# Macaron block on one core: q and k of the first batch made in the last feed-forward chunk, three banks for the maxima, another order at the beginning

**Profiler page.** The page is one execution under the profiler, slowest core; times in us unless marked ns, Lnnn a source line. Parts: engine busy times, 40 slices in busy tenths (PEclk is TensorE's granted clock), DMA queues, the critical chain, the costliest instruction groups (busy, mean ns, idle before and its releaser), DMA issues. The chain is left out here.

```text
span 635.0 us, 18003 instructions
## 1 busy us (share of the span) xinstructions
PE 583.0 (92%) x6596; PEld 501.6 (79%) x6596; DVE 472.9 (74%) x944; ACT 334.7 (53%) x590; POOL 261.2 (41%) x450
## 2 busy tenths in 40 slices
PE   1799999999479999999999999999888799999997
PEld 1688888888457888888888888888665588888886
DVE  4967777776568887978878888887664477777764
ACT  2444444444224776666676656775555444444442
POOL 5774444442635354354434435334111333333320
PEclk9979999999868999999999999999999899999999
DMA  8420000000485775556564657565600000000001
GB/s 273 144 80 1 0 0 0 0 1 1 108 249 153 201 201 146 158 152 198 161 173 134 171 161 198 153 174 145 187 5 2 1 33 33 33 33 33 33 33 34
DMA packets 71140, 63.42 MB, mean 100 GB/s; under 512 B 4130, under 2 KB 64322, under 8 KB 71106
## 3 DMA queue, kind: packets, MB, share of 16 engines
q1 hardware_dynamic: 69922, 62.81, 34.1%
q10 hardware_dynamic: 1184, 0.14, 0.2%
HBM read 33.03 MB, written 29.36 MB: 98 GB/s over the span
## 5 line engine op out<-in xcount | busy, mean ns | idle before, releaser
L662 DVE TENSOR_REDUCE mx<-bank 128x2 f32<-128x512 f32 (+1 forms) x192 | 124.2, 688 | 34.7 <-PE bank L847 34.4
L410 PE MATMUL bank<-w2q,g_hi 128*128 128x256 f32 x512 | 125.5, 286 | 3.1 <-DVE g_lo L309 2.7
L366 ACT ACTIVATE g<-bank,b1c 128x512 f32<-128x512 f32 x128 | 88.3, 690 | 67.9 <-PE bank L405 64.6
L410 PE MATMUL bank<-w2q,g_lo 128*128 128x256 f32 x512 | 123.6, 282 | 0.0
L776 ACT ACTIVATE probs<-bank 128x512 f32<-128x512 f32 x192 | 111.9, 597 | 16.6 <-PE bank L847 9.2
L410 PEld LDWEIGHTS bank<-w2q,g_hi 128*128 128x128 f32 x512 | 97.8, 191 | 4.8 <-issue 1.8
L410 PEld LDWEIGHTS bank<-w2q,g_lo 128*128 128x128 f32 x512 | 97.8, 191 | 0.7
L309 DVE TENSOR_TENSOR g_lo<-g,g_hi 128x512 fp32r<-128x512 f32 x128 | 86.1, 703 | 3.6
L405 PE MATMUL bank<-xt_hi,w1q 128*128 128x512 f32 x256 | 81.7, 401 | 1.5 <-PEq L516 1.5
L405 PE MATMUL bank<-xt_lo,w1q 128*128 128x512 f32 x256 | 81.3, 399 | 0.0
L847 PE MATMUL bank<-k,q 99*64 99x128 bf16 (+1 forms) x1024 | 76.0, 249 | 0.0
(11 more groups left out here) (117 smaller groups left out, 1161.4 us busy)
## 6 DMA issues: line engine op xcount, KB each, us to landing
qk_slots<-parts SPq DMA_DIRECT2D x32, 384.0 KB, 3.7
q<-qk_slots SPq DMA_DIRECT2D x32, 384.0 KB, 3.9
k<-qk_slots SPq DMA_DIRECT2D x32, 384.0 KB, 4.8
qk_slots<-parts SPq DMA_DIRECT2D x32, 256.0 KB, 3.4
res<-x SPq DMA_DIRECT2D x8, 512.0 KB, 3.6
qk_slots<-parts SPq DMA_DIRECT2D x32, 128.0 KB, 3.2
out<-res SPq DMA_DIRECT2D x8, 512.0 KB, 2.9
w1f<-w1t SPq DMA_DIRECT2D x2, 512.0 KB, 6.5
```

What stands on the lines that cost most here:

```text
L366: nc.scalar.activation(g[:, f, :], h_bank[f % 4][:], ACT.Gelu, bias=b1c[:, f:f + 1]).then_inc(g_ready, 1)
L410: last = nc.tensor.matmul(y_bank[t % 2][:, 0:D], part[:, f, t * P:(t + 1) * P], w2q[:, f, :], start=f == 0 and part is g_hi, stop=f == FC ...
L662: nc.vector.tensor_reduce(o, i, AX.X, ALU.max).then_inc(s_done, 1)
```

**Starting point.**

| | before |
|---|---|
| measured | median 639.32 us of 3 (637.78 to 642.04) |
| profiled execution | 637.04 us, span 635.0 us, mean granted clock 0.974 |
| busy in the span | PE 92%, DVE 74%, ACT 53%, POOL 41% |
| 24 to 32 us | PE busy 5.90 of 8 us, granted clock 1.00 |
| 32 to 40 us | PE busy 7.36 of 8 us, granted clock 0.57 |
| last eviction of the first feed-forward stage | 156.27 us |
| first q product of the attention | 157.20 us |
| 168 to 172 us | PE busy 0.00 of 4 us |
| 172 to 184 us | PE busy 8.04 of 12 us, granted clock 0.50 |
| 240 to 440 us (attention) | PE busy 198.83, DVE 165.35, ACT 131.60, POOL 85.94 us |
| 480 to 635 us (second feed-forward) | PE busy 142.49 of 155 us |

**Reference program.**

```python
def _bit_quant(w):
    scale = jnp.maximum(jnp.mean(jnp.abs(w)), EPS)
    w_ternary = jnp.clip(jnp.round(w / scale), -1.0, 1.0)
    return w + jax.lax.stop_gradient(w_ternary - w)
# ffn: w1 (1024, 256), w2 (256, 1024), both through _bit_quant
h = jax.nn.gelu(jnp.einsum('bsd,fd->bsf', x, w1q) + b1, approximate=False)
ffn = jnp.einsum('bsf,df->bsd', h, w2q) + b2
# attention: q, k, v = x @ W.T in 16 heads, rope on q and k
scores = jnp.einsum('bhqd,bhkd->bhqk', q, k) / 4.0      # causal
att = jnp.einsum('bhqk,bhkd->bhqd', softmax(scores), v) # then @ Wo.T
# the block
x = x + 0.5 * ffn(layernorm(x))
x = x + att(layernorm(x))
x = x + 0.5 * ffn(layernorm(x))
```

**Change tried.** Batch 0's normalised x is transposed, and its q and k products, rotation, split and store are done inside the last chunk of the first feed-forward stage; the transposed x of that chunk itself goes to buffers of its own. The attention then starts one period later in its count, with v of batch 0 ahead of it. The maxima get a ring of three banks instead of two, and PV shares its bank with the transposes of the heads. At the beginning, x is rounded before the sums over w2, the mean of w2 is taken inside the first chunk, VectorE makes all of the ternary w2, and ScalarE rounds all of g in that chunk. The constant rows go in on two queues, and the queue no longer waits for them.

```diff
                         sp.wait_ge(attw_in, 80)
+                        for t, runs in enumerate((Q_RUNS, K_RUNS)):
+                            sp.wait_ge(turning.low_s, t + 1)
+                            store_turned(sp, turning, 0, 0, t, runs)
...
-                        pool.wait_ge(s_thr, 4)
-                        for k in range(4):
-                            pool.tensor_scalar(tern[1][:, k * 512:(k + 1) * 512], raw[1][:, k * 512:(k + 1) * 512],
-                                               thr[:, 1, 1:2], None, ALU.is_lt).then_inc(s_low, 1)
                         pool.wait_ge(b2_ready, 1)
+                        pool.wait_ge(s_quant, 1)
...
                         moments(pool, CHUNKS)
+                        for t in range(2):
+                            pool.wait_ge(turning.rope_s, t + 1)
+                            pool.tensor_tensor(rot[:, t, :], by_cos[:, t, :], by_sin[:, t, :], ALU.add).then_inc(turning.rot_s, 1)
+                        for t in range(2):
+                            pool.wait_ge(turning.mid_s, t + 1)
+                            pool.tensor_tensor(parts[0][:, t, 2, :], rest[:, t, :], parts[0][:, t, 1, :], ALU.subtract)\
+                                .then_inc(turning.low_s, 1)
...
                                                            ALU.is_gt, ALU.subtract).then_inc(s_quant, 1)
...
                                 split_xt(dve, 0)
-
-                                dve.wait_ge(s_fold2, 4)
-                                nc.vector.tensor_reduce(wtot[:, 1:2], wsum2[:], AX.X, ALU.add).then_inc(s_tot, 1)
+                        dve.wait_ge(s_fold2, 4)
+                        nc.vector.tensor_reduce(wtot[:, 1:2], wsum2[:], AX.X, ALU.add).then_inc(s_tot, 1)
                         threshold(1)
...
                         nc.vector.tensor_tensor(g_lo[:, f, :], g[:, f, :], g_hi[:, f, :].bitcast(F32), ALU.subtract)\
...
                         piece = slice(k * 512, (k + 1) * 512)
+                        if k == 0:
+                            dve.wait_ge(s_thr, 4)
+                        nc.vector.tensor_scalar(tern[1][:, piece], raw[1][:, piece], thr[:, 1, 1:2], None, ALU.is_lt).then_inc(s_low, 1)
                         dve.wait_ge(s_low, k + 1)
...
+                    def turn_first():
+                        for t in range(2):
+                            dve.wait_ge(turning.qk_ready, t + 1)
+                            rope_products(nc, turning, banks[t], t, cos_t, sin_t).then_inc(turning.rope_s, 1)
+                        for t in range(2):
+                            dve.wait_ge(turning.top_s, t + 1)
+                            nc.vector.tensor_tensor(rest[:, t, :], rot[:, t, :], parts[0][:, t, 0, :], ALU.subtract)\
+                                .then_inc(turning.rest_s, 1)
+
                     def chunk(c, following):
...
                         first = phase == 0 and isinstance(c, int) and c == 0
-                        if following is not None:
-                            if phase == 0 and (first or not isinstance(c, int)):
+                        closing = phase == 0 and isinstance(c, int) and c == LAST
+                        before = phase == 0 and isinstance(c, int) and c == LAST - 1
+                        if closing:
+                            ln_apply(dve, following, n)
+                        elif following is not None:
+                            if phase == 0:
                                 dve.wait_ge(x_in, 16 * c + 32)
...
                         for f in range(FC):
-                            if f in BY_DVE:
+                            if first and f < 2:
+                                ternary_w2(f)
+                            if f in BY_DVE and not first:
                                 dve.wait_ge(g_ready, 4 + FC * gc + f + 1)
...
                             if f > 0:
-                                if first and f % 2 == 1:
-                                    ternary_w2(f // 2)
-                                low_part(gc, f - 1)
-                        low_part(gc, FC - 1)
-                        if following is not None:
+                                if first and f in (2, 3):
+                                    ternary_w2(f)
+                                low_part(gc, f - 1, first)
+                            if closing and f == 3:
+                                split_xt(dve, n)
+                        low_part(gc, FC - 1, first)
+                        if closing:
+                            turn_first()
+                        elif following is not None:
                             ln_apply(dve, following, n)
...
                         for t in range(CT):
-                            if t == 2 and following is not None:
+                            if t == 2 and before:
+                                split_xt(dve, n, last_hi, last_lo)
+                                ln_stats(0)
+                            elif t == 2 and following is not None and not closing:
                                 split_xt(dve, n)
...
                             nc.vector.scalar_tensor_tensor(res[:, CT * c + t, :], y_bank[t % 2][:, 0:D], 0.5,
...
-                    def chunk(c, more):
+                    def chunk(c, more, to=xt_hi):
                         gc = c + base
+                        first = phase == 0 and isinstance(c, int) and c == 0
+                        closing = phase == 0 and isinstance(c, int) and c == LAST
                         for f in range(FC):
...
                             nc.scalar.activation(g[:, f, :], h_bank[f % 4][:], ACT.Gelu, bias=b1c[:, f:f + 1]).then_inc(g_ready, 1)
-                            if f - 1 in BY_ACT:
+                            if f - 1 in BY_ACT or (first and f > 0):
                                 act.wait_ge(g_ready, 4 + FC * gc + f)
                                 nc.scalar.copy(g_hi[:, f - 1, :], g[:, f - 1, :]).then_inc(ghi_act, 1)
-                        if more:
-                            round_xt(act, c + norm + 1)
+                            if closing and f == 1:
+                                round_xt(act, c + norm + 1)
+                        if first:
+                            act.wait_ge(g_ready, 4 + FC * gc + FC)
+                            nc.scalar.copy(g_hi[:, FC - 1, :], g[:, FC - 1, :]).then_inc(ghi_act, 1)
+                        if closing:
+                            for t in range(2):
+                                act.wait_ge(turning.rot_s, t + 1)
+                                nc.scalar.copy(parts[0][:, t, 0, :], rot[:, t, :]).then_inc(turning.top_s, 1)
+                            for t in range(2):
+                                act.wait_ge(turning.rest_s, t + 1)
+                                nc.scalar.copy(parts[0][:, t, 1, :], rest[:, t, :]).then_inc(turning.mid_s, 1)
+                        elif more:
+                            round_xt(act, c + norm + 1, to)
...
+                        round_xt(act, 0)
                         act.wait_ge(w2_in, 32)
...
                                                  accum_out=wsum2[:, k:k + 1]).then_inc(s_fold2, 1)
-                        round_xt(act, 0)
...
+                    def mean_of(m):
+                        pe.wait_ge(s_tot, m + 1)
+                        nc.tensor.matmul(y_bank[m][:, 0:1], ones_mean[:], wtot[:, m:m + 1], start=True, stop=True)\
+                          .then_inc(s_mean, 1)
+
+                    def first_qk(n):
+                        pe.wait_ge(xt_hi_s, KC * n + KC)
+                        pe.wait_ge(xt_lo_s, KC * n + KC)
+                        for t in range(2):
+                            qk_products(nc, banks[t], t, (wqk_hi, wqk_lo), [part[:, :, 0:SEQ] for part in (xt_hi, xt_lo)])\
+                                .then_inc(turning.qk_ready, 1)
+
                     def chunk(c, more):
...
                         first = phase == 0 and isinstance(c, int) and c == 0
+                        closing = phase == 0 and isinstance(c, int) and c == LAST
                         pe.wait_ge(xt_hi_s, KC * n + KC)
...
                         for f in range(FC):
+                            if closing and f == 2:
+                                transpose_x(pe, n + 1)
+                            if closing and f == 6:
+                                first_qk(n + 1)
+                            if f == 2 and first:
+                                mean_of(1)
                             if f == FC // 2 and first:
...
                             pe.wait_ge(g_ready, FC * gc + f + 1)
-                            for i, (k, part) in enumerate((k, part) for part in (xt_hi, xt_lo) for k in range(KC)):
+                            for i, (k, part) in enumerate((k, part) for part in ((last_hi, last_lo) if closing else (xt_hi, xt_lo)) for k in range(KC)):
                                 last = nc.tensor.matmul(h_bank[f % 4][:], w1q[:, k, f * P:(f + 1) * P], part[:, k, :],
...
```

(131 more changed lines are left out.)

18 lines of the change are left out of this document (10 added, 8 removed).

**Forecast.** The prediction saw three stretches with different limits: VectorE's list at the beginning, batch 0's chain between the stages, waits for maxima in the attention. Gains of 4 + 6 + 7 = 17 us lead from 639.3 to 622 us, between 609 and 633.

**Outcome.** Faster: a run takes 1.5% less time than it did.

| | before | after |
|---|---|---|
| measured | median 639.41 us of 4 (637.78 to 642.04) | median 629.91 us of 4 (629.29 to 631.64) |
| ratio after to before | | 0.985, 95% interval 0.9818 to 0.9882 |
| profiled execution | 637.04 us, span 635.0 us, clock 0.974 | 630.32 us, span 628.3 us, clock 0.989 |
| last y tile evicted, first chunk | 42.37 us | 37.34 us |
| last y tile evicted, last-but-one chunk of the stage | 140.17 us | 135.32 us |

The kernel became 9.5 us faster, where 17 were forecast. The milestones, read from the two timelines, show three steps. The first chunk brings 5.0 us. Between the last-but-one chunk and the maxima of batch 1 the lead shrinks from 4.9 to 1.1 us, so the move of q and k costs. From there to the last copy of heads the lead grows again to 6.9 us.

The account below looks back on a forecast made before the run.

Parts of the forecast that it names:

- The beginning: First chunk: VectorE's list gets shorter by about 4 us without GpSimd's ternary pieces, and TensorE gets 4 us back.
- Between the stages: Last feed-forward chunk into attention: stage ends some 6 us later, stores start about 6 us earlier; net gain 6 us.
- The steady attention: Over 290 us of attention, weight loads' waits for VectorE's maxima cost 15 us; a third bank takes perhaps half, 7 us.
- The way in which the forecast saw the kernel become slower: Shared output bank costs PV 19 us over 32 halves, last chunk's stall eats the between-stages gain: 645 us; slower: 0.04.

**Why the forecast had the direction and the range, and one part of three the wrong way.**

The change took the kernel from 639.4 to 629.9 us. 622 us was forecast, between 609 and 633, as the sum of 4 us at the beginning, 6 us between the stages and 7 us in the steady attention. That the time lies in the range is in part luck: one term was wrong by 10.5 us, and the other two gave 3.1 us more than forecast. The main cause of the gain is the third bank for the maxima, and the main cause of the missing half is the move of q and k with what came with it, which costs where it was to gain. With the banks alone the kernel took 630.3 us, 9.3 less than before; with the banks and the new beginning, but q and k of batch 0 left in the attention and the constant rows all on SyncE's queue, 625.4 us; with everything, 629.9 us.

**The beginning: right, 4 us forecast, about 5 measured.** The step said that VectorE's list gets shorter when GpSimd's slow ternary pieces and its hold on VectorE go. The last y tile of the first chunk is evicted 5.0 us earlier (42.37 to 37.34 us), and adding the beginning to the banks made the kernel 4.8 us faster. VectorE's last g_lo part of the chunk ends 3.4 us earlier (34.47 to 31.11 us); how these 3.4 us divide among the edits at the beginning wasn't run apart. The other 1.7 us lie between that part and the eviction, and there the clock differs: from 32 to 40 us TensorE was granted 0.57 of its clock before, a mean between its levels of 1.2 and 2.4 GHz (0.5 and 1.0), after it had waited 2.75 us for VectorE's g_lo in four waits between 28 and 34 us; after the change it was granted 1.00 there. GpSimd slowing VectorE is in the trace before: GpSimd's bias addition ran from 26.24 for 2.94 us, and two g_lo parts that VectorE started at 26.26 took 3.47 us, where two take 1.28 us alone. The Trainium skill, SBUF — State Buffer, in the section on SBUF's two separate sides, says that a GpSimd operation that starts first keeps the shared port pair for its whole length and that a VectorE operation with two SBUF inputs then waits; by that rule the first part would wait some 2.9 us and both would be done at about 30.5 us. The trace agrees in part: the first part took 0.68 us, as it does alone, the second 2.87 us, and it ended at 29.73, 0.55 us behind GpSimd's operation. The times of GpSimd's operations in a profile are rough, so which of the two began first isn't shown.

**Between the stages: the step that failed, 6 us of gain forecast, 4.5 us of loss measured.** The forecast said that the last chunk ends 6 us later, that the stores of batch 0 start 6 us earlier, and that batch 1's chain starts at once. It took the 6 us of the stores as the net gain and set nothing against it for the later end of the stage. All three came out worse.

- The last chunk ends 12.4 us later, 163.54 against 151.12 us in the kernel without the move. The trace shows where: q and k products 2.95 us (144.90 to 147.85), waits of 1.49 us for the normalised x and 1.44 us for its rest in front of them, 4.3 us for the evictions behind the rope and the rests, and 1.6 us because TensorE came out of that wait at a lower clock (0.57 granted from 158 to 162 us; the second products of the last two tiles took 5.6 us, from 157.9 to 163.5, against 4.0 us before, from 152.2 to 156.2). That sums to 11.8 us, and the chunk before had ended 0.3 us later (135.32 against 135.03 us). The forecast had the first and the fourth of these terms, at 2.9 and 4 us, and lacked the rest.
- The stores start 2.8 us earlier (158.67 against 161.46 us) and not 6, because their chain waits for a q and k product that stands behind six of eight first products and for VectorE's last g_lo part. The load of q is issued a mere 0.4 us earlier (167.98 against 168.41 us), with its constant rows in between on SyncE's queue.
- Batch 1's chain doesn't start at once. Its k product needs the bank of v of batch 0, and the copy out of that bank stands on ScalarE behind three transfers of constant rows, which take 5.5 us to issue. TensorE idled 4.31 us. With these transfers behind the copy the kernel took 627.6 us, 2.3 less: about half of the 4.5 us is the price of where these transfers stand, and not of the move itself. The Trainium skill, DMA: Bandwidth & Descriptors, in the section on issuing engines, says that starting transfers from several engines saves no more than the sequencer's time to start them. Here that time was what counted: the same three took 3.5 us to issue on SyncE's queue before (0.97, 1.55 and 1.02 us) and 5.4 us on ScalarE's after the change.
- So the path changed. Without the move, TensorE's first scores of batch 0 wait 2.48 us for the load of k, and their maxima begin at 175.21 us. With it, the scores wait for no load (they start at 178.33 us, right behind batch 1's v), and VectorE comes to the maxima at 180.75 us, straight from batch 1's rests and the rest of its x. With batch 1's chain the later one, an earlier load of batch 0 gains nothing.

Repairing the order of the evictions as well shortened the wait of 4.3 us to 1.55 us, but left the time at 627.1 us: the next stage starts only when SyncE has issued the six stores, and TensorE idled 4.45 us for that. So even with both repairs the move shows no gain: the kernel without it took 625.4 us, 1.6 us less, though single times of the two overlap. In the traces the last copy of heads comes at 481.4 us with both repairs and at 480.1 us without the move.

**The steady attention: right, 7 us forecast, 6.9 us in the traces and 9.3 us in the medians.** The step said that the weight loads' 10.8 us of waits for the maxima in 200 us overstate what TensorE loses and that half would come back. The waits vanish completely, and a period shrinks from 19.26 to 18.70 us between the copies of heads: 0.56 us where the waits shown came to about 1.0. The reason for the half is in the spacing of the rows: the two waits of a half are counted with 0.26 us each on the weight load, and without them the matmuls behind them start 0.23 and 0.09 us sooner. The forecast also said that PV (the product of probabilities and v) would find the normalised heads ready in most periods, although the bank is shared now. It does: in the stretch from 240 to 440 us no wait of PV for them shows. There is one of 0.68 us in the first period that has a PV and one of 0.90 us in the last, where TensorE has no scores left.

The way in which the forecast saw the kernel become slower, 0.6 us of PV's wait in each of 32 halves, shows in none of the runs. Its other half, that the last chunk eats the gain between the stages, came true.

What stays open: the banks gained 2.4 us more in the medians than in the pair of traces. The profiled execution of the kernel before was 2.4 us faster than that kernel's median, and in which stretch its other executions take longer wasn't traced. The ring of three and the shared bank were only run together.

**What to carry to other kernels.**

Work that is moved into the end of a stage to start a chain sooner must be counted on every engine's list: what it delays there (here 12.4 us) stands against how much earlier the last link of the chain is issued (here 0.4 us for the load) and the work behind it begins (here the maxima, 5.5 us later), and not against how much earlier the chain begins. A ring that makes the busiest engine wait in short pieces in each round can be worth a bank. Don't count the waits in full (here about half of them, 0.56 of 1.0 us a period, came back), and look whether the bank taken away has its work done by the time it is needed. Before putting transfers on a compute engine's queue to spread them, look at what stands behind them on that engine.

**What the hardware showed that was not expected.**

- Issuing a transfer took anything from 0.37 to 3.14 us, and what sets it wasn't tested: three constant-row transfers took 0.97, 1.55 and 1.02 us on SyncE's queue before, and 1.63, 0.74 and 3.05 us on ScalarE's after, when SyncE issued too; the load of q took 0.37 us to issue before and 3.14 us after.
- After an idle time of 4.28 us TensorE worked at a granted clock of 0.57 for the next 4 us, and matmuls that had come every 0.12 us came every 0.21 us. After 1.55 us of idle time at the same place it kept 1.00. So the 2.7 us saved there brought the stage's end forward by 4.9 us.
- The second feed-forward stage, which is the same in all kernels here, took between 138.5 us (before) and 140.9 us (the change without the move, granted clock 0.96 from 480 to 621 us) from the last copy of heads to the last eviction. Differences of that size between two single traces say nothing of the change, which is why the parts are compared at the last copy of heads.
